# Second attention: one side tile in 13 instead of 14, units of three tiles, 64 tiles of lead

**Profiler page.** How to read it: one execution, slowest core, us unless ns; L and a number is a source line. 1 busy time by engine, 2 the same in 40 slices (tenths; PEclk the granted TensorE clock), 3 DMA queues, 4 the chain that set the end, 5 groups by cost and what they waited for, 6 DMA issues and landing times. The chain is left out here.

```text
span 1791.6 us, 23346 instructions
## 1 busy us (share of the span) xinstructions
PE 1529.9 (85%) x8229; PEld 593.5 (33%) x8229; DVE 1373.1 (77%) x2850; ACT 1331.0 (74%) x1373; POOL 156.4 (9%) x153
## 2 busy tenths in 40 slices
PE   5689788988888887577659999999999999995996
PEld 3464244544545545534221111111111111113342
DVE  7777999999999999554356888888888878862334
ACT  5736778888888777422239999999999999993442
POOL 3750111102011110010000000000000000000000
PEclk8869899999999998678659999999999999997998
DMA  3440769779688697553000000500230000003200
GB/s 113 130 133 0 153 138 225 158 159 227 151 199 180 145 226 183 135 143 96 4 18 1 1 1 8 71 1 1 30 49 1 1 1 1 1 1 101 95 0 12
DMA packets 70419, 147.64 MB, mean 82 GB/s; under 512 B 22121, under 2 KB 40770, under 8 KB 69370
## 3 DMA queue, kind: packets, MB, share of 16 engines
q0 software_dynamic: 13616, 75.73, 21.1%
q1 hardware_dynamic: 56250, 69.50, 14.1%
q10 hardware_dynamic: 432, 0.85, 0.1%
HBM read 56.82 MB, written 14.02 MB: 40 GB/s over the span
## 5 line engine op out<-in xcount | busy, mean ns | idle before, releaser
L2028 ACT ACTIVATE ex<-ps 128x2048 f32<-128x2048 f32 x460 | 675.6, 1613 | 4.8 <-PE ps L1950 2.9
L1996 PE MATMUL ps<-ex,V 128*9 128x512 f32 x2980 | 418.6, 596 | 2.5 <-ACT o L2021 2.3
L853 PE MATMUL ps<-K,qst 128*128 128x512 f32 (+1 forms) x832 | 392.0, 602 | 31.3 <-ACT srow L923 22.0
L1054 DVE MAX8 cand<-srow 128x8 f32<-128x200 f32 (+1 forms) x1024 | 319.7, 361 | 8.8 <-ACT srow L923 8.7
L1950 PE MATMUL ps<-Q,K 52*128 52x512 bf16 x1632 | 286.6, 385 | 27.1 <-ACT ex L2028 20.6
L1014 DVE SCALAR_TENSOR_TENSOR both<-srow,top,both 128x1536 f32<-128x1536 f32 (+1 forms) x128 | 239.7, 1873 | 22.1 <-ACT both L940 22.1
L923 ACT COPY srow<-ps 128x1024 f32<-128x1024 f32 (+1 forms) x224 | 205.0, 923 | 45.6 <-PE ps L853 41.1
L940 ACT ACTIVATE both<-srow,shift 128x1536 f32<-128x1536 f32 (+1 forms) x128 | 209.5, 1639 | 22.5 <-DMA both<-both 21.0
L853 PEld LDWEIGHTS ps<-K,qst 128*128 128x128 f32 x832 | 149.9, 197 | 166.7 <-issue 115.6
L1950 PEld LDWEIGHTS ps<-Q,K 52*128 52x128 bf16 x1632 | 55.3, 94 | 407.5 <-ACT ex L2028 370.5
L2042 DVE TENSOR_SCALAR part<-ps 128x512 f32<-128x512 f32 x110 | 76.0, 691 | 119.9 <-PE ps L1950 69.1
(11 more groups left out here) (342 smaller groups left out, 1590.7 us busy)
## 6 DMA issues: line engine op xcount, KB each, us to landing
both<-both POOLq DMA_DIRECT2D x69, 768.0 KB, 8.8
v_ring<-v_rows SPq DMA_DIRECT2D x84, 256.0 KB, 4.9
both<-both POOLq DMA_DIRECT2D x23, 898.0 KB, 13.1
K<-k_parts SPq DMA_DIRECT2D x48, 204.0 KB
k_parts<-kl SPq DMA_DIRECT2D x12, 384.0 KB, 2.6
shares<-share_rows SPq DMA_DIRECT2D x8, 512.0 KB, 7.9
V<-v_rows SPq DMA_DIRECT2D x4, 900.0 KB, 6.3
v_rows<-v1g SPq DMA_DIRECT2D x12, 288.0 KB, 3.6
```

The costliest lines, as they stand in the source:

```text
L853: last = M.matmul(ps[:, BANK_OF[item] + b, 0:c1 - c0], qst[:, h, :], K0[:, c0:c1], start=True, stop=True)
L1054: last = V.max(eight, srow[:, n % SLOTS, c0:c1])
L1996: last = M.matmul(out, V1[:, quad % 2, g, VW * j:VW * j + VW], moving, start=g == 0, stop=False, tile_position=(0, 32 * j))
L2028: C.activation(ex1[:, s:s + n, :], ps[:, b:b + n, :], ACT.Exp)\
```

**Timings so far.**

| what | value |
|---|---|
| time, median of 3 runs | 1792.21 us (1791.32 to 1792.8) |
| the profiled execution's own time, and its span | 1793.38 us, 1791.6 us |
| 1300 to 1400 us, TensorE matmuls busy | 96.65 us |
| 1300 to 1400 us, ScalarE busy | 99.30 us |
| 1300 to 1400 us, VectorE busy | 82.89 us |
| 1300 to 1400 us, granted clock of TensorE | 1.00 |
| waits of ScalarE's exponential for scores, 940 to 1625 us | 2.9 us, 6 times |
| side tiles read by VectorE | 110 |

**Reference program.**

```python
q = (x @ wq + bq).reshape(B, Sq, H, D).transpose(0, 2, 1, 3)
k = (y @ wk + bk).reshape(B, -1, H, D).transpose(0, 2, 1, 3)
v = (y @ wv + bv).reshape(B, -1, H, D).transpose(0, 2, 1, 3)
scores = jnp.einsum('bhqd,bhkd->bhqk', q, k) / jnp.sqrt(jnp.asarray(D, x.dtype))
attn = jax.nn.softmax(scores, axis=-1)
out = jnp.einsum('bhqk,bhkd->bhqd', attn, v)
out = out.transpose(0, 2, 1, 3).reshape(B, Sq, E)
return out @ wo + bo
```

**Modification.** The period of the side tiles goes from 14 to 13 tiles, the lead from 62 to 64 tiles, and every unit but the first holds three tiles, also the one beside a side tile. The banks, the slots in SBUF and all waits stay.

```diff
         NSLOT = 2 * RUN
-        PERIOD = 2 * RUN
-        AHEAD = 62
+        PERIOD = 2 * RUN - 1
+        AHEAD = 64
...
         while tile < TOTAL:
-            size = (THREE if unit % 2 else FOUR) - (unit in side_at)
+            size = THREE if unit else FOUR
             held = []
```

**Effect.** New time over old: 1.0038, so close to no change.

| | before | after |
|---|---|---|
| time, median of 20 runs | 1791.26 us | 1798.2 us (1792.41 to 1807.29) |
| ratio after / before | | 1.0038, 95% interval 1.0026 to 1.005 |
| span of the profiled execution | 1791.6 us | 1795.6 us |
| second attention, first exponential to the end of the last drain of bank 7 | 939.09 to 1625.37: 686.3 us | 935.37 to 1629.29: 693.9 us |
| ScalarE busy, 1000 to 1600 us | 595.88 us | 591.83 us |

The kernel became slower by 0.38%: 1791.26 x 0.0038 = 6.8 us, by the interval 4.7 to 9.0. In the profiles the stage that was changed grew by 7.6 us. The spans differ by 4.0 only because the stages ahead of it, which the change doesn't touch, happened to end 3.7 us earlier in the second profile. So the stage is what to compare, not the span; each stage time is that of one profiled execution.

A forecast was written before the change was run, and what follows sets the result against it. ScalarE was taken to set the pace in the second attention, TensorE close behind. ScalarE's own +0.5 us and waits of 9 to 19 us, perhaps less, were taken as +10 us: 1802 us, 8 in 10 between 1790 and 1815.

The forecast's parts named there:

- ScalarE alone comes out even: Second attention, ScalarE's exponentials: 8 tiles fewer at 0.419 us, 37 units more at 0.104 us fixed, about +0.5 us.
- TensorE gets no cheaper: Second attention, TensorE: scores of three tiles hold it 0.53 us, of four 0.54, a group's sum 0.98.
- prices per step: TensorE: 1.52 us with a sum, scores alone 0.53 or 0.54; ScalarE: 1.36 us for three tiles, 1.78 for four.
- TensorE gets later by 0.16 us a step: Second attention: each step with a sum beside three tiles puts TensorE 0.16 us later; beside four it regains 0.26.
- ScalarE can take 0.5 to 0.6: Second attention: TensorE may lag at most 0.6 us, perhaps 0.5, before ScalarE waits; after the change the lag reaches 0.64 to 0.80.
- the waits in runs of sums: After the change, ScalarE waits 0.04 to 0.3 us per run of sums, 9 to 19 us in all at the full rate.
- The 0.45: Kernel before, second attention: units of four reset TensorE's lag, to at most about 0.45 us beside a unit of three.
- VectorE keeps up: VectorE, 83% busy before the change, should keep up at some 90% after it.
- The strongest way to the other side: TensorE's lag stays within the slack; fewer ScalarE tiles and shorter stage ends save some 4 us: 1788 us.

**Why the prediction was right, and which term was off.**

*The forecast.* 1802 us, between 1790 and 1815, slower; measured 1798.2, slower by 6.8 us of the 10 forecast. The main cause is the one that it named: TensorE's steps with a group's sum (1.51 us) are longer than ScalarE's exponential of three tiles (1.33 us from start to start), and the units of four that let TensorE catch up are gone, so that ScalarE waits for scores. With the sums shortened by a quarter in both kernels, the stage took 675.6 us before the change and 674.9 after it; whole, 686.3 and 693.9. The loss of 7.6 us exists only while the sums are long. No run separates the new period of the side tiles from the units of three. That the size came so near is partly luck: the loss of the changed kernel was taken too small (10 us for 19.0), that of the kernel before was left out (10.7), and the two misses nearly cancel.

*ScalarE alone comes out even.* The prediction added 0.5 us for it. With the short sums the changed kernel's stage was 0.7 us shorter. The balance held, but not the size of its terms: the prediction read 0.104 us fixed per unit from busy time, and the starts show 1.33 us for three tiles and 1.76 for four, that is 0.43 per tile and about 0.05 fixed. In the kernel before, a unit of four and the next:

```profile
1303.04 1.98 ACT L2028 ACTIVATE ex<-ps 128x2048 f32<-128x2048 f32 x1
1304.80 1.56 ACT L2028 ACTIVATE ex<-ps 128x1536 f32<-128x1536 f32 x1
```

A part of the difference comes of the price per tile, read as 0.419, and a part is waiting that lay hidden in the busy time; with the sums shortened the busy time fell from 675.6 to 671.6 us. How much is which stays open.

*TensorE gets no cheaper.* It got dearer. Over the second attention its matmuls were busy for 660.0 us before and 680.7 after, with the same number of them. The scores of three tiles hold it as long as those of four (0.53 and 0.54 us), so 37 more units cost it an estimated 37 x 0.53 = 19.6 us. The prediction's prices per step hold this, but its text doesn't say it.

*TensorE gets later by 0.16 us a step, and ScalarE can take 0.5 to 0.6.* The step measured 0.18. ScalarE's slack, how late TensorE may be before ScalarE waits, can be read from one run of four in the changed kernel: the scores that began at 1304.83 us had their exponential 1.18 us later, while scores that ScalarE waits for have theirs 0.64 later, so the slack was 0.54. Three steps of 0.18 use it up, and the start behind the fourth sum was late by 1.51 - 1.33 = 0.18, on average over all such starts 0.14. The prediction didn't have the steps of 1.72 us, in which three of the four tiles scored go to the same half of TensorE's rows: 28 before, 33 after.

*The mis-sized term: the waits in runs of sums.* For the kernel before, the prediction counted no more waiting than the 4.8 us that ScalarE was idle before its exponentials, as the four-tile units were to hold TensorE's lag at 0.45 us; for the changed one it added 9 to 19 us at the full rate, of which it took 10. The 0.45 is the step that failed. About half of the runs of seven sums have units of 3, 3, 4, 3, 3, 3 and 4 tiles, where five threes and one four come before the last start beside a three. By the prediction's own prices the lag there reaches 5 x 0.16 - 0.26 = 0.54; by the measured ones it is an estimated 5 x 0.18 - 0.25 = 0.65, more than the slack. So the kernel before was waiting already, most of all in runs with a step of 1.72 us: 7.0 of the 12.0 us by which its starts behind three to seven sums were late. One of these runs, TensorE first, then ScalarE:

```profile
1274.56 0.82 PE L1950 MATMUL ps<-Q,K 52*128 52x512 bf16 x4
1275.31 1.04 PE L1996 MATMUL ps<-ex,V 128*9 128x512 f32 x8
1276.28 0.60 PE L1950 MATMUL ps<-Q,K 52*128 52x512 bf16 x3
```
```profile
1273.95 1.45 ACT L2028 ACTIVATE ex<-ps 128x1536 f32<-128x1536 f32 x1
1275.41 1.45 ACT L2028 ACTIVATE ex<-ps 128x1536 f32<-128x1536 f32 x1
1276.92 1.45 ACT L2028 ACTIVATE ex<-ps 128x1536 f32<-128x1536 f32 x1
1278.44 1.88 ACT L2028 ACTIVATE ex<-ps 128x2048 f32<-128x2048 f32 x1
```

The starts are 1.46, 1.51 and 1.52 us apart instead of 1.33, and at most 0.07 us of each lies idle between two instructions. Short sums gave the kernel before 10.7 us of stage back. The changed kernel loses 19.0, at the upper end of what was forecast; only the 8.3 beyond what was lost before are new, and 0.7 of them come back in ScalarE's work. What was sized as an addition was mostly a sum that had been there. Exponentials overlap by their ends, by 0.12 us behind a wait and by more the longer none comes, so a start that is late by less shortens the overlap and leaves no idle time to be seen.

*VectorE keeps up.* It did, busy for 87.6% (525.84 of 600 us). When the scores' wait for its reading of bank 3 was moved two units later, the stage took 693.5 us, for 693.9 in the changed kernel.

*The strongest way to the other side*, a lag within the slack and 1788 us, didn't come. Nor did the stage end sooner: ScalarE's wait ahead of its last copy out of bank 7 was 1.65 us before and 1.66 after. The lead of 64 tiles isn't to blame: with 62 the stage was 695.6 us.

**What to carry to other kernels.**

A smaller unit isn't free for the engine that feeds it: here TensorE pays as much to score three tiles as four. By the step times above, 16 units took TensorE an estimated 14 x 1.51 + 2 x 0.53 = 22.2 us before the change and ScalarE 12 x 1.33 + 4 x 1.76 = 23.0; after it 13 x 1.51 + 3 x 0.53 = 21.2 and 16 x 1.33 = 21.3. The change took away the little time that TensorE had to spare.

When two engines run as close as that, compare them step by step and not by their totals alone: ScalarE waited because the long steps came in runs longer than the two sets of banks, taking turns, could bridge. Making all units equal took away the long unit in which the other engine caught up. To see what waiting costs already, shorten the suspected engine's work in both kernels: the difference between the two kernels names the cause, and the drop of the old kernel tells how much of it was there before.

**What the runs showed of the hardware that was not expected.**

The duration of an exponential isn't its cost. With the sums shortened by a quarter, the mean of all exponentials was 1.74 us in the changed kernel, for 1.46 whole, while they started every 1.33 us in both where nothing waited. The timeline of the changed kernel with shorter sums, single exponentials (start, duration):

```profile
1306.38 1.72 ACT L2028 ACTIVATE ex<-ps 128x1536 f32<-128x1536 f32 x1
1307.71 1.73 ACT L2028 ACTIVATE ex<-ps 128x1536 f32<-128x1536 f32 x1
1309.04 1.74 ACT L2028 ACTIVATE ex<-ps 128x1536 f32<-128x1536 f32 x1
1310.37 1.76 ACT L2028 ACTIVATE ex<-ps 128x1536 f32<-128x1536 f32 x1
```

In these lines the recorded duration grows by some 0.01 us with every start that had no wait before it; after a wait it falls back to 1.45, as at 1311.51 us in the whole changed kernel. The faster stage has the longer instructions, so the distance between starts has to be read. The Trainium skill, "ScalarE: Activation LUTs", section "What ACT_TABLE_LOAD costs", gives 0.833 ns an element, an estimated 0.427 us for 512; the trace agrees (a start is 1.76 us ahead of the next for four tiles, 1.33 for three: 0.43 us). The same section of the Trainium skill says that neighbours overlap by about 93 ns; the four lines above overlap by 0.39 to 0.41 us, and the measurement decides.
